# An adaLN block with attention and a mixture of experts: the attention stage's turns in another order

### What is the reference?

```python
def _attn(x, Wk, Wq, Wv):
    K, Q, V = x @ Wk, x @ Wq, x @ Wv
    scores = jnp.einsum('bnd,bmd->bnm', Q, K) / jnp.sqrt(jnp.float32(d))
    scores = jnp.where(causal[None, :, :], scores, -jnp.inf)
    return jax.nn.softmax(scores, axis=-1) @ V

def _moe_forward(hidden_states, ...):
    shared = jax.nn.silu(x @ sg_w.T) * (x @ su_w.T) @ sd_w.T
    scores = jax.nn.sigmoid(x @ gate_w.T) + gate_bias
    group_scores = scores.reshape(T, G, E // G).max(axis=-1)
    _, sel_groups = lax.top_k(group_scores, TG)          # 4 of 8 groups
    topk_w, topk_i = lax.top_k(scores * mask, K)         # 6 of 64 experts
    topk_w = topk_w / (topk_w.sum(axis=-1, keepdims=True) + 1e-08)
    comb = jnp.zeros((T, E), x.dtype).at[jnp.arange(T)[:, None], topk_i].add(topk_w)
    h = jax.nn.silu(einsum('th,eih->eti', x, eg_w)) * einsum('th,eih->eti', x, eu_w)
    return shared + jnp.einsum('eti,ehi,te->th', h, ed_w, comb)

mod = (_silu(c) @ wmod).reshape(16, 6, 1, -1)
sa, ca, ga, sb, cb, gb = (mod[:, k] for k in range(6))
...
h = _layernorm(x) * (1 + ca) + sa
x = x + ga * _attn(h, Wk, Wq, Wv)
h = _layernorm(x) * (1 + cb) + sb
x = x + gb * _moe_forward(h, ...)
```

### What does the change do?

Nothing is computed otherwise and no instruction is added to a chunk's work; the calls of the attention stage's loops stand in another order on TensorE, ScalarE, VectorE and GpSimd.

- VectorE takes the first statistics of chunks 1 and 2 and the first normalised rows of chunk 1 ahead of the loop; in the loop the statistics are three chunks in front of the turn and the normalised rows two, where both were one.
- The scores of chunk i and its row maxima are made in turn i, in two halves: TensorE puts other work between the halves. Before, VectorE took the maxima one turn later.
- On TensorE the router's matmuls open a turn, one turn later than they closed it before; ScalarE's tanh follows the probabilities.
- The second residual addition opens a VectorE turn.
- The transposes of the expert weights of chunks 0 to 5 go to the key side's bank (bank 1) in place of bank 5 and come one turn later; the first gate matmuls of the shared experts wait until those are copied.

```diff
--- before.py
+++ after.py
@@ -255,7 +255,7 @@
         xnT_ps = [bank[0], bank[5]]
         g_ps, v_ps = bank[1], bank[2]
         attn_ps = [bank[3], bank[4]]
-        combT_ps, logit_ps, o_ps = bank[5], bank[6], bank[7]
+        combT_ps, logit_ps, o_ps = [bank[1]] * (NC_ - 2) + [bank[5]] * 2, bank[6], bank[7]
 
         gate_ps = [bank[0], bank[2]]
         up_ps = [bank[1], bank[3]]
@@ -458,17 +458,20 @@
                                         ALU.mult).then_inc(comb_done, 1)
 
             deviation(0, 0)
+            deviation(0, 1)
+            gate_values(0)
+            deviation(0, 2)
             for i in range(NC_ + 2):
+                if i >= 2:
+                    split_rows(i - 2)
                 if i + 1 < NC_:
-                    deviation(0, i + 1)
+                    gate_values(i + 1)
+                if 1 <= i <= NC_:
+                    deviation(1, i - 1)
                 if i >= 4:
                     combine(i - 4)
-                if 1 <= i <= NC_:
-                    deviation(1, i - 1)
-                if i < NC_:
-                    gate_values(i)
-                if i >= 2:
-                    split_rows(i - 2)
+                if i + 3 < NC_:
+                    deviation(0, i + 3)
             combine(NC_ - 2)
             for c in range(NC_):
                 shared_hidden(c)
@@ -543,7 +546,7 @@
                 for q in range(BPC):
                     act_e.wait_ge(max_done, BPC * c + q + 1)
                     wait(act_e, pT_mm, BPC * (c - 1) + q + 1)
-                    wait(act_e, x2_done, c)
+                    wait(act_e, rsum_done, c)
                     for r, w in enumerate((slice(0, P), slice(P, SW))):
                         ins = nc.scalar.activation(probs[:, q, w], attn_ps[q][:, w], ACT.Exp,
                                                    bias=neg_max[:, 2 * q + r:2 * q + r + 1],
@@ -574,7 +577,7 @@
                 act_e.wait_ge(combT_mm, c + 1)
                 if c >= 2:
                     act_e.wait_ge(comb_out[c % 2], 16 * (c // 2 + 1 - c % 2))
-                nc.scalar.activation(combT[:, c % 2, :], combT_ps[0:E, :], ACT.Copy,
+                nc.scalar.activation(combT[:, c % 2, :], combT_ps[c][0:E, :], ACT.Copy,
                                      accum_out=comb_sum[:, c:c + 1]).then_inc(combT_done, 1)
 
             def silu_step(at, c):
@@ -623,23 +626,26 @@
 
             act_e.wait_ge(qk_mm, 1)
             nc.scalar.activation(wqk[:], bank[3][:, 0:D], ACT.Copy, scale=float(D) ** -0.5).then_inc(wqk_ready, 1)
-            for i in range(NC_ + 2):
-                if i < NC_:
-                    modulated_rows(i)
+            modulated_rows(0)
+            key_side(0)
+            for i in range(NC_ + 3):
                 if 1 <= i <= NC_:
                     probabilities(i - 1)
+                if i >= 3:
+                    router_tanh(i - 3)
+                if 1 <= i <= NC_:
                     values(i - 1)
                     transposed_probabilities(i - 1)
-                if i < NC_:
-                    key_side(i)
-                if i >= 2:
+                if 2 <= i < NC_ + 2:
                     normalised(i - 2)
-                if i >= 2:
+                if i + 1 < NC_:
+                    modulated_rows(i + 1)
+                if 2 <= i < NC_ + 2:
                     expert_rows(i - 2)
-                if i >= 2:
-                    router_tanh(i - 2)
-                if i >= 4:
-                    comb_rows(i - 4)
+                if i >= 5:
+                    comb_rows(i - 5)
+                if i + 1 < NC_:
+                    key_side(i + 1)
             for c in range(NC_):
                 if c in COMB_BEFORE:
                     comb_rows(COMB_BEFORE[c])
@@ -700,6 +706,7 @@
                     pe.wait_ge(mod_copied, 2)
                 pe.wait_ge(hT_done, c + 1)
                 wait(pe, gT_done, c)
+                wait(pe, combT_done, c - 5)
                 nc.tensor.matmul(g_ps[:], wqk[:], hT[c % 2][:], start=True, stop=True).then_inc(g_mm, 1)
 
             def values(c):
@@ -710,22 +717,21 @@
                                            wv_g[c % 2][:, t // 2, :], start=True, stop=True)
                 ins.then_inc(v_mm, 1)
 
-            def scores(c):
-                if c == 0:
+            def scores(c, q):
+                if c == 0 and q == 0:
                     keep_warm(WARM_GAP)
                 pe.wait_ge(gT_done, c + 1)
                 g, h = gT[c % 2], hT[c % 2]
-                for q in range(BPC):
-                    wait(pe, pT_done, BPC * (c - 1) + q + 1)
-                    r0 = slice(SEQ * q, SEQ * q + P)
-                    r1 = slice(SEQ * q + P, SEQ * (q + 1))
-                    s = attn_ps[q]
-                    nc.tensor.matmul(s[:, 0:P], g[:, r0], h[:, r0], start=True, stop=False)
-                    nc.tensor.matmul(s[:, 0:P], ident[:], causal[:], start=False, stop=True)
-                    nc.tensor.matmul(s[:, P:2 * P], g[:, r1], h[:, r0], start=True, stop=True)
-                    nc.tensor.matmul(s[:, 2 * P:SW], g[:, r1], h[:, r1], start=True, stop=False)
-                    nc.tensor.matmul(s[:, 2 * P:SW], ident[:], causal[:], start=False,
-                                     stop=True).then_inc(s_mm, 1)
+                wait(pe, pT_done, BPC * (c - 1) + q + 1)
+                r0 = slice(SEQ * q, SEQ * q + P)
+                r1 = slice(SEQ * q + P, SEQ * (q + 1))
+                s = attn_ps[q]
+                nc.tensor.matmul(s[:, 0:P], g[:, r0], h[:, r0], start=True, stop=False)
+                nc.tensor.matmul(s[:, 0:P], ident[:], causal[:], start=False, stop=True)
+                nc.tensor.matmul(s[:, P:2 * P], g[:, r1], h[:, r0], start=True, stop=True)
+                nc.tensor.matmul(s[:, 2 * P:SW], g[:, r1], h[:, r1], start=True, stop=False)
+                nc.tensor.matmul(s[:, 2 * P:SW], ident[:], causal[:], start=False,
+                                 stop=True).then_inc(s_mm, 1)
 
             def transposed_probabilities(c):
                 for q in range(BPC):
@@ -751,7 +757,6 @@
                 ins.then_inc(o_mm, 1)
 
             def second_rows(c):
-                wait(pe, combT_done, c - 2)
                 wait(pe, h2T_done, c)
                 transposes(1, c)
 
@@ -766,10 +771,13 @@
 
             def comb_rows(c):
                 pe.wait_ge(comb_done, c + 1)
-                pe.wait_ge(h2T_done, min(c + 3, NC_))
+                if c < NC_ - 2:
+                    pe.wait_ge(gT_done, min(c + 6, NC_))
+                else:
+                    pe.wait_ge(h2T_done, NC_)
                 wait(pe, combT_done, c)
                 for t in range(TPC):
-                    ins = nc.tensor.transpose(combT_ps[0:E, t * P:(t + 1) * P], comb[:, t, :], ident[:])
+                    ins = nc.tensor.transpose(combT_ps[c][0:E, t * P:(t + 1) * P], comb[:, t, :], ident[:])
                 ins.then_inc(combT_mm, 1)
 
 
@@ -820,30 +828,36 @@
                                               ident[:])
                 ins.then_inc(yT_mm, 1)
 
-            for i in range(NC_ + 2):
-                if i < NC_:
-                    first_rows(i)
+            first_rows(0)
+            key_side(0)
+            for i in range(NC_ + 3):
+                if i >= 3:
+                    router(i - 3)
                 if 1 <= i <= NC_:
                     values(i - 1)
+                    transposed_probabilities(i - 1)
+                if 1 <= i <= NC_:
+                    attention_out(i - 1)
                 if i < NC_:
-                    key_side(i)
-                if 1 <= i <= NC_:
-                    transposed_probabilities(i - 1)
-                    attention_out(i - 1)
-                if i >= 2:
+                    scores(i, 0)
+                if i + 1 < NC_:
+                    first_rows(i + 1)
+                if 2 <= i < NC_ + 2:
                     second_rows(i - 2)
+                if i >= 5:
+                    comb_rows(i - 5)
+                if i + 1 < NC_:
+                    key_side(i + 1)
                 if i < NC_:
-                    scores(i)
-                if i >= 2:
-                    router(i - 2)
-                if i >= 4:
-                    comb_rows(i - 4)
+                    scores(i, 1)
 
 
 
             for c in range(NC_):
                 if c in COMB_BEFORE:
                     comb_rows(COMB_BEFORE[c])
+                if c == 0:
+                    pe.wait_ge(combT_done, NC_ - 2)
                 gate_up(-NC_, 0, c)
 
                 if c == FIRST_AT:
@@ -1037,6 +1051,13 @@
             link(clamp(ga_row[:], D))
             dve.sem_inc(ga_row_done, 1)
             link(clamp(modT[:, GB, :], BATCH))
+            sum_stats(0, 1)
+            mean_variance(0, 1)
+            variance_eps(0, 1)
+            normalised_rows(1)
+            sum_stats(0, 2)
+            mean_variance(0, 2)
+            variance_eps(0, 2)
 
             def split_pair(wd, u, n):
 
@@ -1081,30 +1102,30 @@
```

(43 more changed lines are left out.)

### What does the profiler show before the change?

The page is one execution under the profiler, slowest core; times in us unless marked ns, Lnnn a source line. Parts: engine busy times, 40 slices in busy tenths (PEclk is TensorE's granted clock), DMA queues, the critical chain, the costliest instruction groups (busy, mean ns, idle before and its releaser), DMA issues.

```text
span 364.3 us, 6276 instructions
## 1 busy us (share of the span) xinstructions
PE 330.8 (91%) x1623; PEld 251.5 (69%) x1623; DVE 311.0 (85%) x872; ACT 214.9 (59%) x452; POOL 222.1 (61%) x226
## 2 busy tenths in 40 slices
PE   8778868888668999999999999999999999999993
PEld 4567657776555667777777777777777777777661
DVE  3776799997796579999999999999999999999564
ACT  1355877666757756565665656565656656565441
POOL 3122366554474568685868777686858687877440
PEclk9999999999969999999999999999999999999998
DMA  4470000000001689192939476674939393855034
GB/s 130 129 186 0 3 1 14 17 1 18 14 16 30 149 162 211 34 216 57 213 76 184 102 150 136 116 169 83 196 56 226 80 198 77 175 113 117 0 104 130
DMA packets 24598, 37.26 MB, mean 102 GB/s; under 512 B 9968, under 2 KB 20352, under 8 KB 21248
## 3 DMA queue, kind: packets, MB, share of 16 engines
q1 hardware_dynamic: 24576, 37.00, 46.4%
HBM read 33.82 MB, written 3.17 MB: 102 GB/s over the span
## 4 chain that ended last, share of the span: by engine, by line
POOL 37%; issue 24%; PE 14%; ACT 11%; DVE 8%; DMA 3%; POOLq 1%; SPq 0%; ACTq 0%; DVEq 0%
POOL weighted L483 29%; ACT xn L521 3%; POOL wd_lo L493 2%; POOL gu_lo L491 2%; DVE hidden L1054 2%; ACT hid_hi L599 2%; ACT probs L548 2%; PE bank L805 2%; PE bank L763 2%; POOL gu_lo L489 2%; PE bank L689 1%; DMA ga_all<-ga_dram 1%; POOL rstd L420 1%; DMA x_all<-x 1%; PE bank L709 1%
## 5 line engine op out<-in xcount | busy, mean ns | idle before, releaser
L483 POOL TENSOR_TENSOR weighted<-silu,comb_b 128x512 f32<-128x512 f32 x104 | 135.4, 1302 | 58.9 <-ACT silu L584 58.7
L584 ACT ACTIVATE silu<-bank 128x512 f32<-128x512 f32 x112 | 67.0, 598 | 46.3 <-PE bank L787 45.9
L785 PE MATMUL bank<-h_hi,gu_lo 128*128 128x512 f32 x224 | 93.4, 417 | 0.3 <-issue 0.2
L1059 DVE TENSOR_TENSOR hid_lo<-hidden,hid_hi 128x512 fp32r<-128x512 f32 x98 | 81.6, 833 | 11.0 <-ACT hid_hi L599 3.2
L786 PE MATMUL bank<-h_lo,gu_hi 128*128 128x512 f32 x224 | 88.7, 396 | 0.0
L787 PE MATMUL bank<-h_hi,gu_hi 128*128 128x512 f32 x224 | 88.6, 395 | 0.0
L599 ACT CAST hid_hi<-hidden 128x512 fp32r<-128x512 f32 x98 | 61.0, 622 | 46.1 <-DVE hidden L1054 45.7
L1054 DVE TENSOR_TENSOR hidden<-bank,weighted 128x512 f32<-128x512 f32 x104 | 70.6, 679 | 6.9 <-POOL weighted L483 6.7
L1066 DVE TENSOR_TENSOR acc<-bank,acc 128x512 f32<-128x512 f32 x106 | 71.5, 675 | 0.1
L785 PEld LDWEIGHTS bank<-h_hi,gu_lo 128*128 128x128 f32 x224 | 42.2, 188 | 24.5 <-DVE hidden L1054 12.9
L787 PEld LDWEIGHTS bank<-h_hi,gu_hi 128*128 128x128 f32 x224 | 42.2, 188 | 10.2
(11 more groups left out here) (168 smaller groups left out, 484.4 us busy)
## 6 DMA issues: line engine op xcount, KB each, us to landing
comb_b<-comb_dram SPq DMA_DIRECT2D x52, 512.0 KB, 6.9
x_all<-x SPq DMA_DIRECT2D x8, 256.0 KB, 6.7
out<-y SPq DMA_DIRECT2D x8, 256.0 KB, 2.3
gu_raw<-w_gu SPq DMA_DIRECT2D x28, 64.0 KB, 4.0
comb_dram<-combT SPq DMA_DIRECT2D x8, 128.0 KB, 2.3
wd_raw<-w_down SPq DMA_DIRECT2D x26, 32.0 KB, 3.2
ga_all<-ga_dram SPq DMA_DIRECT2D x1, 768.0 KB, 6.3
wmod_sb<-wmod SPq DMA_DIRECT2D x1, 384.0 KB, 3.4
```

Of the source, the lines that this page charges most:

```text
L483: nc.gpsimd.tensor_tensor(weighted[c % 2][:], silu[c % 2][:], comb_b[u][:, chunk_cols(c)], ALU.mult).then_inc(weighted_done, 1)
L584: nc.scalar.activation(silu[c % 2][:], gate_ps[c % 2][:], ACT.Silu).then_inc(silu_done, 1)
L785: nc.tensor.matmul(dst[:], gu_lo[u][:, half, :], hi, start=True, stop=False)
L1059: v.tensor_tensor(hid_lo[c % 2][:], hidden[c % 2][:], hid_hi[c % 2][:], ALU.subtract).then_inc(low_done, 1)
```

### How long did it take before?

| | |
|---|---|
| median of 3 runs | 369.26 us |
| lowest, highest | 367.68, 369.28 us |
| the profiled execution | 366.13 us |
| its span in the trace | 364.3 us |
| PE, DVE, ACT, POOL busy over the span | 330.8, 311.0, 214.9, 222.1 us |

### What did the forecast say?

The prediction took VectorE's work and a ring of waits to bound each attention turn. Turns -7.8, start +1.8 and late halves +1.0 summed to -5.0 us, giving 364.3 us, range 360.0 to 368.6.

### Did it help?

The edit cost 0.89% of the run time.

The changed kernel took 370.99 us (median of 8 runs, 369.37 to 373.08) against 367.57 us for the kernel before on the same chips (8 runs, 366.87 to 369.28). The ratio is 1.0089, with a 95% interval of 1.0058 to 1.0120: it is slower by 0.9%, where 1.3% faster was forecast, and outside the range. The profiled execution took 371.07 us with a span of 369.3 us, 5.0 us more than the one before.

The account below looks back on a forecast made before the run.

Parts of the forecast that it names:

- The drain keeps its length: Behind the last residual addition: the drain and the experts after it were to take as long as before.
- The seven turns get 7.8 us shorter: Between the residual additions of chunks 0 and 7: from 73.1 to 65.3 us, with the fourth turn staying bound by VectorE.
- The wait of 2.05 us before the tanh: In turns with routing, ScalarE waits for the router's matmuls; the change was to take this wait out of the ring.
- the ring of waits: Around a turn: ScalarE waits 2.05 us for router matmuls closing TensorE's turn, and only then reaches the next chunk's rows.
- strongest counter-case: Mid-turn, second-half scores wait behind the next key side: 1.3 us more per turn, 9.1 in all, kernel 373.4 us.
- 1.8 us for the late start: At the start: chunk 0's maxima wait behind chunk 2's statistics until near 19.5 us; first residual addition 1.8 us later.
- The further 1 us put aside for late halves: In the attention turns: 1 us of loss allowed for halves of scores that reach VectorE late.

### Why was the prediction wrong?

**The main cause.** The change was forecast to win 7.8 us in the turns of the attention stage and to leave the drain behind them alone. Measured, the seven turns won 3.3 us (73.12 to 69.78) and the drain, from the last residual addition to the first down matmul of the shared experts, lost 5.1 us (16.70 to 21.82). The start took 2.6 us more and the rest 0.6, so without the drain's loss the two traced kernels would have been even (-3.3 + 2.6 + 0.6 = -0.1 us). The drain is the main cause of the slower kernel: with three things of its last turns put back (GpSimd's call, the bank of chunk 5's weights, the place of the last chunk's statistics), and the seven turns as long as changed (69.79 us), the ratio to the kernel before fell from 1.0089 to 1.0012 and the drain from 21.8 to 18.8 us. That the forecast gain did not come at all is the work of two steps that failed by about as much: the drain by 5.1 us and the turns by 4.5 us.

**"The drain keeps its length": wrong, 5.1 us.** This is the step that made the kernel slower. The chain behind the last residual addition can be cut at five starts: the variance of chunk 7, whose rows in VectorE's timeline before and after are

```profile
99.08 0.16 DVE L927 TENSOR_SCALAR var_eps<-mean_var 128x4 f32<-128x4 f32 x1
```

```profile
99.47 0.16 DVE L941 TENSOR_SCALAR var_eps<-mean_var 128x4 f32<-128x4 f32 x1
```

then TensorE's transposes of chunk 7's rows (102.43 and 103.00 us), its transposes of chunk 5's weights (106.39 and 108.82), the first gate matmul (107.10 and 110.65) and the first down matmul (112.64 and 117.03). The five stretches were 3.1, 3.4, 4.0, 0.7 and 5.5 us before and 4.3, 3.5, 5.8, 1.8 and 6.4 us after; the differences of 1.1, 0.2, 1.9, 1.1 and 0.8 us make up the 5.1 us. What single edits gave back for each cause overlaps, so the figures below don't add up to 5.1 us.

- GpSimd combined the weights of chunk 5 behind the split of chunk 7's rows. The split waits for the last chunk (105.20 us), and TensorE then stood 1.65 us and VectorE 1.44 us for the weights. Putting the one call back saved 2.1 us of drain in the changed kernel; the same call moved late in the kernel before cost 2.1 us there (370.33 against 367.21 us, ratio 1.0075). The diff showed this reordering.
- The gate now waits for the copy of chunk 5's weights, as these lie in its bank: 0.77 us of wait in the trace. With the bank put back the drain was 1.6 us shorter.
- VectorE puts five routing steps of chunk 4 among the second statistics of chunk 7. From the residual addition to the variance it was 99.08 - 95.94 = 3.1 us before and 99.47 - 95.21 = 4.3 us after. In the run with three things put back it was 2.6 us, but only 0.4 us of that reached TensorE (7.4 us from the residual addition to the transposes of chunk 7's rows, against 7.8): GpSimd now split chunk 6's rows ahead of taking the variance up, which the change had also turned round.
- The routing as a whole runs behind. VectorE's timeline of the kernel before, with the last step for chunks 4 and 6 (L1004) around the last residual addition (L956):

```profile
93.41 0.18 DVE L1004 RECIPROCAL wsum<-wsum 128x4 f32<-128x4 f32 x1
...
95.94 1.12 DVE L956 SCALAR_TENSOR_TENSOR x_all<-bank,rsum,x_all 128x128 f32<-128x128 f32 x4 [1.59 <-PE bank L749]
...
107.76 0.18 DVE L1004 RECIPROCAL wsum<-wsum 128x4 f32<-128x4 f32 x1
```

and of the changed kernel (L1018), whose last residual addition started at 95.21 us:

```profile
99.55 0.17 DVE L1018 RECIPROCAL wsum<-wsum 128x4 f32<-128x4 f32 x1
...
111.30 0.18 DVE L1018 RECIPROCAL wsum<-wsum 128x4 f32<-128x4 f32 x1
```

Before, chunk 4's choice of experts was done 2.5 us ahead of the last residual addition; after, it is done 4.3 us behind it. The residual addition (the attention's, the only one in this stage) was moved to the head of VectorE's turn, in front of six steps of routing of one chunk and two of the next, so it comes earlier while these steps, about 2.8 us of work (3.5 us from 96.25 to 99.72 less 1.5 us of statistics, and 0.85 us for the two), are still to be done. By this estimate most of the 3.3 us that the turns seem to win is only a landmark that moved within its turn. The end of the routing of chunk 6 moved from 107.94 to 111.48 us, 3.5 us later. In the changed kernel this was not yet the last wait: the chain of waits goes over GpSimd's split of chunk 7's rows, and chunk 6's weights, ready at 113.09 us, were taken by TensorE at 113.37 us without a wait. In the run with three things undone it was the next one: TensorE stood 1.62 us for chunk 6's weights, the chain of waits went through VectorE's routing alone from 97.0 to 109.1 us, and the drain stayed 2.1 us above that of the kernel before. So the routing's lag for these 2.1 us is read from that run's trace; a version with the residual addition behind the routing again was not run.

VectorE's order is its program's order, and so is GpSimd's: in the changed kernel's trace VectorE had chunk 5's choice ready at 105.26 us, and GpSimd took it up at 107.34 us, behind a split that waited for the last chunk. The Trainium skill ("Perfetto Trace Analysis", Tensor Engine Instruction) has ScalarE, VectorE and GpSimd as strict first-in, first-out, while TensorE's queue can pull weight loads forward. For GpSimd this trace agrees: the call that stood ready for 2.1 us did not pass the split.

**"The seven turns get 7.8 us shorter": right in direction, wrong in size.** Turn by turn the forecast was 8.9, 8.9, 9.8, 10.4, 9.3, 9 and 9 us; measured were 9.1, 9.4, 12.4, 10.3, 9.8, 10.3 and 8.5. The wait of 2.05 us before the tanh of the router's scores did vanish in the six turns that had it (behind the last residual addition the tanh now stood 2.12 us for VectorE's routing of chunk 4). But the ring of waits, which each turn has to go round through TensorE and ScalarE, did not open; it closed over other work. Its links in the changed kernel are shown by the chain of waits, from the attention output (L752, L755) over half the scores (L729, L733), the next chunk's transposes (L695), its rows (hT), the second rows (h2T) and the copy of the expert weights (combT) to the key side (L710):

```profile
76.78 0.45 PE bank L695 x4
...
77.72 0.56 ACT hT L515
78.28 0.91 ACT h2T L515 x2
79.19 0.57 ACT combT L580 x2
...
79.89 1.10 PE bank L710 x2
```

This turn, 76.41 to 86.72 us, took 10.31 us with VectorE busy for only 7.47 us; the statistics that had been moved out of it freed an engine that, by the chain of waits, did not set it. In the third turn, forecast at 9.8 us and measured at 12.4, VectorE stood 2.39 us for the second half of the scores and then had the memset and the split of the shared weights (1.8 us) ahead of it. The forecast's own strongest counter-case, that TensorE and VectorE stand for each other at the second half of the scores, is real as a wait (9.3 us in five waits), but taking it away wins nothing: with the halves together again, the seven turns took 72.5 us in place of 69.8 and the kernel 373.5 us. How much of these 2.7 us the halving saves is not settled, as VectorE was also busy for 3.8 us more with the same instructions in that run. And with the copy of the expert weights moved behind the key side the turns were no shorter (70.4 us for the seven), since a wait of 0.96 us came up ahead of the probabilities.

**"1.8 us for the late start": about right.** The maxima of chunk 0 started at 19.00 us, 0.5 us ahead of the forecast 19.5, held by chunk 2's statistics, whose data came at 17.60 us. The first residual addition came at 25.43 us against 22.82. Seven traces with the new order have it at 24.3 to 25.8 us (mean 25.2), two with the old at 22.8 and 24.5 us; so the start costs some 1.6 us, and it moves by a microsecond from run to run. The further 1 us put aside for late halves is contained in the turns as measured.

**The clock.** In the kernel before, the granted clock is 0.50 from 102 to 108 us and 0.90 from 108 to 110 us; in the changed one it is 0.50 from 100 to 116 us, as in this window:

```profile
108.00:110.00 2.00, 1.06 (x4) 0.53 (x4) 1.07 (x6) 0.09 (x1) 0.68 (x2) 0.50 0.00 0
```

Its gate and up matmuls for chunks 0 and 1 took 0.43 us each until 116 us; in the kernel before they took 0.23 us from 108.5 us on. TensorE had stood 4.72, 1.65 and 0.77 us in the stretch ahead. The Trainium skill ("TensorE: Matmul & The Clock Gate", What's actually happening) has the throttled state as the default, which activity releases. The trace agrees: the granted clock fell while TensorE stood the 4.72 us and came back behind the gate and up matmuls of two chunks, between the levels of 1.2 GHz (0.50) and 2.4 GHz (1.00). Kept busy with matmuls on zeros through the idle stretch, TensorE had the full clock up to 108 us, and the drain was 1.6 us shorter. So the half clock made the loss larger; it is not its only cause, as TensorE still stood 2.48 and 0.77 us for chunk 5's weights and their copy in that run.

### What carries over to other kernels?

A change of order in a software pipeline has to be read three times, for the filling, for a full turn and for the last turns: a call that costs nothing in a full turn stands in the last ones behind work for which everything has to come in. Measure the gain of a turn at the work that ends last, here the routing, and not at a landmark that the change moves within its turn. And before work is moved off a busy engine, look for the ring of waits that closes each turn, and see which of its links the change takes out and which it puts in.

### What did the runs show of the hardware?

- The clock column read 1.00 over the first 16 us of the changed kernel's trace, while its 512-column matmuls on zeros took 0.43 us each until about 14 us (five in 2.34 us from 9.13 us) and 0.22 us later; in the trace of the kernel before they were at 0.22 us from 7.73 us on (five in 1.24 us). At the start, the length of a known matmul tells the clock better than that column. The moment at which it rises differs from run to run: of six more traces of kernels with the new order, the first five such matmuls behind 7 us took 2.34 us in two and 1.24 us in four.
- The same four VectorE instructions that normalise a chunk's rows took 1.1 us in some turns and 1.94 us in others (from 73.79 us in the changed kernel), the latter while GpSimd ran `comb` beside them (74.12 us). In the run with the halves of the scores together, one of VectorE's routing instructions took 1.46 us in place of 0.39 (from 83.11 us), also beside GpSimd (83.02 us). The Trainium skill ("GPSIMD Engine Reference", Key points) has the two engines share their SBUF interfaces; that GpSimd made the difference here was not tested.
